# Routing stage of a graph and expert kernel: bulk slot one-hots, earlier y transposes, and a layer normalisation shared by two engines

**Trace summary.** How to read it: one execution, slowest core, us unless ns; L and a number is a source line. 1 busy time by engine, 2 the same in 40 slices (tenths; PEclk the granted TensorE clock), 3 DMA queues, 4 the chain that set the end, 5 groups by cost and what they waited for, 6 DMA issues and landing times. The chain is left out here.

```text
span 1129.0 us, 14790 instructions
## 1 busy us (share of the span) xinstructions
PE 828.1 (73%) x3636; PEld 530.9 (47%) x3636; DVE 706.4 (63%) x1899; ACT 494.7 (44%) x1198; POOL 558.7 (49%) x591
## 2 busy tenths in 40 slices
PE   4699357776777878767777675799967159999950
PEld 2366234443444444444444433344454148888840
DVE  7666448787787887878878788822265932222226
ACT  0233666565665656656566511121143024444410
POOL 2011677777777777777777504000000037777730
PEclk9899559899988898998889896999978569999985
DMA  5011754344333344344343300260011012322338
GB/s 170 14 48 48 189 178 108 109 108 110 107 108 109 108 109 108 107 110 110 107 110 109 87 0 1 88 222 0 1 50 67 0 47 94 94 94 94 94 120 267
DMA packets 66873, 107.36 MB, mean 95 GB/s; under 512 B 16473, under 2 KB 49262, under 8 KB 66798
## 3 DMA queue, kind: packets, MB, share of 16 engines
q0 software_dynamic: 25728, 71.99, 22.7%
q1 hardware_dynamic: 41070, 34.50, 9.6%
HBM read 88.73 MB, written 17.72 MB: 94 GB/s over the span
## 5 line engine op out<-in xcount | busy, mean ns | idle before, releaser
L600 POOL DMA_INDIRECT steps_rows<-node_table,plan_step_srcI x416 | 396.8, 954 | 135.5 <-issue 114.2
L970 PE MATMUL steps_psHome<-steps_rows,steps_hotHome 128*128 128x272 f32 x832 | 308.0, 481 | 64.4 <-DVE edges_home L756 33.9
L756 DVE TENSOR_TENSOR edges_home<-edges_home,steps_psHome 128x272 f32 x416 | 180.0, 433 | 96.9 <-PE steps_psHome L970 71.4
L970 PEld LDWEIGHTS steps_psHome<-steps_rows,steps_hotHome 128*128 128x128 f32 x832 | 151.7, 216 | 151.1 <-DVE edges_home L756 85.5
L644 ACT ACTIVATE steps_away<-plan_iota,plan_negRel 128x128 bf16<-128x128 f32 x416 | 132.0, 389 | 0.0
L835 DVE TENSOR_TENSOR steps_rows<-steps_rows,steps_psExp 128x1024 f32<-128x1024 f32 x104 | 126.3, 1214 | 0.3 <-ACT steps_psExp L671 0.3
L1705 POOL DMA_INDIRECT experts_xg<-x_rows,dense_gatherI x60 | 67.8, 1129 | 109.4 <-POOLq L1884 91.5
L679 ACT CAST steps_hotHome<-steps_hot 128x512 f32<-128x512 bf16 x104 | 64.2, 617 | 66.2 <-PE steps_psHome L970 66.2
L1712 POOL DMA_INDIRECT expert_rows<-experts_zo,dense_scatterI x60 | 59.6, 993 | 36.4 <-DVE experts_zo L1766 26.4
L251 PE MATMUL project_psQKV<-nodes_wqkv,project_xnT_ring 128*128 128x512 f32 (+1 forms) x200 | 69.9, 493 | 0.0
L647 ACT ACTIVATE steps_hot<-steps_away 128x512 bf16<-128x512 bf16 x104 | 65.5, 630 | 3.3
(11 more groups left out here) (301 smaller groups left out, 1267.8 us busy)
## 6 DMA issues: line engine op xcount, KB each, us to landing
steps_rows<-node_table,plan_step_srcI POOLq DMA_INDIRECT x416, 2.8
experts_z<-expert_rows SPq DMA_DIRECT2D x12, 512.0 KB, 8.8
node_table<-project_qkv SPq DMA_DIRECT2D x25, 132.0 KB, 1.7
edges_x_rows<-node_table SPq DMA_DIRECT2D x1, 3200.0 KB
edges_x_rows<-in_x_dram SPq DMA_DIRECT2D x1, 3072.0 KB
dense_xN<-in_x_dram SPq DMA_DIRECT2D x1, 3072.0 KB
dense_ew<-in_L_ffn_expert_w_dram SPq DMA_DIRECT2D x4, 768.0 KB
x_rows<-route_x SPq DMA_DIRECT2D x6, 512.0 KB, 2.9
```

The costliest lines, as they stand in the source:

```text
L600: pool.indirect_dma_start(rows[b % RING][:, s, 0:ROW], None, io["table"], bass.IndirectOffsetOnAxis(plan["srcI"][:, b * SB + s:b * SB + s ...
L756: nc.vector.tensor_tensor(h, h, psHome[(k * SB + s) % BANKS][:, 0:HOME], ALU.add).then_inc(home_added, 1)
L970: nc.tensor.matmul(psHome[(k * SB + s) % BANKS][:, 0:HOME], hotHome[:, s // G % 2, s % G, :], rows[k][:, s, :], start=True, stop=True).the ...
```

**Timings so far.**

| | before |
|---|---|
| time, median of 3 runs | 1130.13 us (1129.2 to 1131.16) |
| profiled execution: time, span | 1130.74 us, 1129.0 us |
| VectorE in the routing phase: first instruction, last | 816.98 us, 908.70 us |
| TensorE busy, granted clock, 817.00 to 861.70 us | 30.92 of 44.70 us, 0.77 |
| TensorE busy, granted clock, 861.70 to 890.00 us | 8.66 of 28.30 us, 0.67 |
| TensorE busy, granted clock, 890.00 to 912.00 us | 5.91 of 22.00 us, 0.50 |

**Reference program.**

```python
x = x + gnn(_layernorm(x), edge_index, ...)
features = _layernorm(x)                                   # 3125 x 256
rh = relu(features @ router_w1 + router_b1)                # 128 wide
expert_logits = softmax(rh @ router_w2 + router_b2)        # 6 experts
top_w, top_i = top_k(expert_logits, 2)
routing_weights = softmax(top_w)
# three dense layers of each expert; of these the two chosen are summed with routing_weights
x = x + combined
```

**Change tried.** The second half of each normalised chunk (tiles 2 and 3) is computed by ScalarE as `x * rstd - mean * rstd`; VectorE keeps tiles 0 and 1 and computes the product `ln_negmean`. VectorE takes a chunk's statistics ahead of the normalisation of the chunk before. Three chunks of `y` are transposed before the loop instead of two; the square root of a chunk is taken two chunks ahead; the logits of a chunk stand behind the transposes of the next. The one-hots of the slots are made by one comparison for `hi_hot` and five for `lo_hot`, with broadcast operands in bf16; ScalarE multiplies the 50 one-hots by their tile numbers, and the owner products run in two passes of 50, lane first, tile number second.

```diff
--- before.py
+++ after.py
@@ -1330,9 +1330,12 @@
     posI = a.sb("posI", [P, 2 * NT], I32)
     hiI = a.sb("hiI", [P, 2 * NT], I32)
     hiF = a.sb("hiF", [P, 2 * NT])
-    loF = a.sb("loF", [P, 2 * NT])
     lo1 = a.sb("lo_hot", [P, 2 * NT, P], BF16)
-    hi1 = a.sb("hi_hot", [P, 2 * NT, 2, SLOTC], BF16)
+    hi1 = a.sb("hi_hot", [P, 2, 2 * NT, SLOTC], BF16)
+    hiP = a.sb("hi_lane", [P, 2 * NT, SLOTC], BF16)
+    hi16 = a.sb("hi16", [P, 2 * NT], BF16)
+    lo16 = a.sb("lo16", [P, 2 * NT], BF16)
+    nm = a.sb("ln_negmean", [P, NT])
     owner = a.sb("owner", [P, 2, SLOTC])
     row = a.sb("row", [P, SLOTC])
     empty = a.sb("empty", [P, SLOTC])
@@ -1380,17 +1383,25 @@
     exp_ready = a.sem("exp_ready")
     hits_ready = a.sem("hits_ready")
     ranked = a.sem("ranked")
-    hot_ready = a.sem("hot_ready")
+    rstd_ready = a.sem("rstd_ready")
+    x2_scaled = a.sem("x2_scaled")
+    slot_ready = a.sem("slot_ready")
+    hi_ready = a.sem("hi_ready")
+    hiP_ready = a.sem("hiP_ready")
+    hiA_ready = a.sem("hiA_ready")
+    lo_ready = a.sem("lo_ready")
     owner_done = a.sem("owner_done")
     block = a.ctx.enter_context(nc.Block())
 
     chunks = [(m, m % 2, min(MC, NT - m * MC)) for m in range(CHUNKS)]
     HOTG = 10
+    XV = 2
 
     @block.sync
     def _(sp):
         for m, k, tiles in chunks:
             sp.wait_ge(x2_ready, m + 1)
+            sp.wait_ge(x2_scaled, min(m + 1, N // W))
             sp.dma_start(io["x2"][m * W:m * W + tiles * P, :].rearrange("(j p) d -> p j d", p=P), x2[:, k, 0:tiles, :]).then_inc(x2_out[k], 16)
         sp.wait_ge(x2_out[0], 16 * ((CHUNKS + 1) // 2))
         sp.wait_ge(x2_out[1], 16 * (CHUNKS // 2))
@@ -1441,18 +1452,39 @@
                 act.wait_ge(l_done, m - 1)
             nc.scalar.activation(rh[:, k, 0:tiles * P], psR[:, 0:tiles * P], ACT.Relu, bias=wts["rb1"][:, 0:1]).then_inc(r_relu, 1)
 
+        def scale_x2(m, k, tiles):
+            act.wait_ge(rstd_ready, m + 1)
+            if m >= 2:
+                act.wait_ge(x2T_done, (m - 1) * DC)
+                act.wait_ge(x2_out[k], 16 * (m // 2))
+            for j in range(XV, tiles):
+                t = m * MC + j
+                last = nc.scalar.activation(x2[:, k, j, :], xN[:, t, :], ACT.Identity, bias=nm[:, t:t + 1], scale=rs[:, t:t + 1])
+            if tiles > XV:
+                last.then_inc(x2_scaled, 1)
+
         shift_y(*chunks[0])
         shift_y(*chunks[1])
+        ln_std(*chunks[0])
+        shift_y(*chunks[2])
+        ln_std(*chunks[1])
+        scale_x2(*chunks[0])
         for m, k, tiles in chunks:
-            ln_std(m, k, tiles)
+            if m + 3 < CHUNKS:
+                shift_y(*chunks[m + 3])
+            copy_x2T(m, k, tiles)
             if m + 2 < CHUNKS:
-                shift_y(*chunks[m + 2])
-            copy_x2T(m, k, tiles)
+                ln_std(*chunks[m + 2])
+            if m + 1 < CHUNKS:
+                scale_x2(*chunks[m + 1])
             router_relu(m, k, tiles)
         act.wait_ge(arg_ready, 1)
         nc.scalar.activation(le[:], lg[:], ACT.Exp).then_inc(exp_ready, 1)
         act.wait_ge(arg_ready, 2)
         nc.scalar.activation(ew[:], dw[:], ACT.Exp).then_inc(exp_ready, 1)
+        act.wait_ge(hi_ready, 1)
+        for i in range(2 * NT):
+            nc.scalar.activation(hi1[:, 1, i, :], hi1[:, 0, i, :], ACT.Copy, scale=float(i + 1)).then_inc(hiA_ready, 1)
 
     @block.tensor
     def _(pe):
@@ -1467,6 +1499,7 @@
 
         def transpose_x2(m, k, tiles):
             pe.wait_ge(x2_ready, m + 1)
+            pe.wait_ge(x2_scaled, min(m + 1, N // W))
             for c in range(DC):
                 if m >= 1:
                     pe.wait_ge(x2T_ready, (m - 1) * DC + c + 1)
@@ -1491,23 +1524,30 @@
 
         transpose_y(*chunks[0])
         transpose_y(*chunks[1])
+        transpose_y(*chunks[2])
         for m, k, tiles in chunks:
             transpose_x2(m, k, tiles)
-            if m + 2 < CHUNKS:
-                transpose_y(*chunks[m + 2])
+            if m + 3 < CHUNKS:
+                transpose_y(*chunks[m + 3])
+            if m >= 1:
+                logits(*chunks[m - 1])
             router(m, k, tiles)
-            logits(m, k, tiles)
+        logits(*chunks[-1])
 
         pe.wait_ge(consts, 3)
         pe.wait_ge(hits_ready, 1)
         flat = hits[:].rearrange("p e j -> p (e j)")
         nc.tensor.matmul(psRank[:, 0:NEXP * NT], before[:], flat, start=True, stop=True)
         nc.tensor.matmul(psTot[:, 0:NEXP * NT], ones[:], flat, start=True, stop=True).then_inc(ranked, 1)
-        for g in range(2 * NT):
-            if g % HOTG == 0:
-                pe.wait_ge(hot_ready, g // HOTG + 1)
-            last = nc.tensor.matmul(psOwner[:, 0:2 * SLOTC], lo1[:, g, :], hi1[:, g, :, :].rearrange("p a c -> p (a c)"),
-                                    start=(g == 0), stop=(g == 2 * NT - 1))
+        pe.wait_ge(hiP_ready, 1)
+        for n in range(2):
+            for i in range(2 * NT):
+                if n == 0:
+                    pe.wait_ge(lo_ready, i // HOTG + 1)
+                else:
+                    pe.wait_ge(hiA_ready, i + 1)
+                last = nc.tensor.matmul(psOwner[:, n * SLOTC:(n + 1) * SLOTC], lo1[:, i, :], hiP[:, i, :] if n == 0 else hi1[:, 1, i, :],
+                                        start=(i == 0), stop=(i == 2 * NT - 1))
         last.then_inc(owner_done, 1)
 
     @block.vector
@@ -1531,7 +1571,7 @@
         c.mark(nc.vector.memset(reset[:, :, 0:1], 0.0))
         c.mark(nc.vector.tensor_scalar(valid[:], lane[:], float(NTAIL), None, ALU.is_lt))
 
-        for m, k, tiles in chunks:
+        def gather_stats(m, k, tiles):
             t0 = m * MC
             dve.wait_ge(yT_done, m + 1)
             for b in range(-(-tiles // 2)):
@@ -1547,14 +1587,26 @@
                 c.mark(nc.vector.bn_aggr(mv[:, j, :], st[:, j, :]))
             c.join()
             nc.vector.tensor_scalar(va[:, t0:t0 + tiles], mv[:, t0:t0 + tiles, 1], EPS, None, ALU.add).then_inc(var_ready, 1)
+
+        def normalize(m, k, tiles):
+            t0 = m * MC
+            t = slice(t0, t0 + tiles)
             dve.wait_ge(std_ready, m + 2)
-            c.link(nc.vector.reciprocal(rs[:, t0:t0 + tiles], sdv[:, t0:t0 + tiles]))
+            c.link(nc.vector.reciprocal(rs[:, t], sdv[:, t]))
+            c.link(nc.vector.scalar_tensor_tensor(nm[:, t], mv[:, t, 0], -1.0, rs[:, t], ALU.mult, ALU.mult))
+            apart(dve, rstd_ready)
             if m >= 2:
                 dve.wait_ge(x2T_done, (m - 1) * DC)
                 dve.wait_ge(x2_out[k], 16 * (m // 2))
-            for j in range(tiles):
+            for j in range(min(tiles, XV)):
                 last = nc.vector.tensor_scalar(x2[:, k, j, :], xN[:, t0 + j, :], mv[:, t0 + j, 0:1], rs[:, t0 + j:t0 + j + 1], ALU.subtract, ALU.mult)
             last.then_inc(x2_ready, 1)
+
+        gather_stats(*chunks[0])
+        for m in range(CHUNKS):
+            if m + 1 < CHUNKS:
+                gather_stats(*chunks[m + 1])
+            normalize(*chunks[m])
 
         dve.wait_ge(l_done, CHUNKS)
         over6 = lambda v: bcast(v.unsqueeze(2), [P, NT, NEXP])
@@ -1601,16 +1653,18 @@
         c.link(nc.vector.tensor_copy(posI[:], pos[:]))
         c.link(nc.vector.tensor_scalar(hiI[:], posI[:], 7, None, ALU.arith_shift_right))
         c.link(nc.vector.tensor_copy(hiF[:], hiI[:]))
-        c.link(nc.vector.scalar_tensor_tensor(loF[:], hiF[:], -float(P), pos[:], ALU.mult, ALU.add))
+        c.mark(nc.vector.scalar_tensor_tensor(lo16[:], hiF[:], -float(P), pos[:], ALU.mult, ALU.add))
+        c.mark(nc.vector.tensor_copy(hi16[:], hiF[:]))
+        c.join()
+        apart(dve, slot_ready)
+        c.link(nc.vector.tensor_tensor(hi1[:, 0, :, :], bcast(iota16[:, 0:SLOTC].unsqueeze(1), [P, 2 * NT, SLOTC]),
+                                       bcast(hi16[:].unsqueeze(2), [P, 2 * NT, SLOTC]), ALU.is_equal))
+        apart(dve, hi_ready)
+        nc.vector.tensor_scalar(hiP[:], hi1[:, 0, :, :], lane[:, 0:1], None, ALU.mult).then_inc(hiP_ready, 1)
         for g in range(0, 2 * NT, HOTG):
-            for i in range(g, g + HOTG):
-                c.mark(nc.vector.tensor_scalar(hi1[:, i, 1, :], iota16[:, 0:SLOTC], hiF[:, i:i + 1], float(i + 1), ALU.is_equal, ALU.mult))
-            c.join()
-            for i in range(g, g + HOTG):
-                c.mark(nc.vector.tensor_scalar(lo1[:, i, :], iota16[:], loF[:, i:i + 1], None, ALU.is_equal))
-            c.mark(nc.vector.tensor_scalar(hi1[:, g:g + HOTG, 0, :], hi1[:, g:g + HOTG, 1, :], 0.0, lane[:, 0:1], ALU.is_gt, ALU.mult))
-            c.join()
-            apart(dve, hot_ready)
+            t = slice(g, g + HOTG)
+            nc.vector.tensor_tensor(lo1[:, t, :], bcast(iota16[:].unsqueeze(1), [P, HOTG, P]),
+                                    bcast(lo16[:, t].unsqueeze(2), [P, HOTG, P]), ALU.is_equal).then_inc(lo_ready, 1)
         c.link(nc.vector.tensor_tensor(past_[:], bcast(tileNo[:].unsqueeze(2), [1, ETILES, NEXP]),
```

**Forecast.** TensorE's own order was to bound the loop; 6.5 us gained there, 3.4 lost to the late start and 1.1 gained in the one-hots were put at about 3.5 together: 1126.6 us, between 1122.5 and 1130.5.

**Outcome.** Run time went down by 1.2%.

The changed kernel takes 1116.18 us (median of 4 runs, 1115.05 to 1117.18), beside 1130.39 us for the kernel before in the same rounds (4 runs). The ratio is 0.9875, 95% interval 0.986 to 0.989: about 14 us faster, where 3.5 had been forecast and the range ended at 1122.5 us.

What follows compares the result with a forecast made beforehand.

Steps and rivals of the forecast that it cites:

- that ring of engines: Routing loop before the change: ScalarE takes a chunk's root only behind the previous chunk's Relu; VectorE stood 4.12 us; 6.4 us a chunk.
- TensorE's own order: Bound left in the routing loop: x2 transposes, wait for the y shift behind the Relu, y transposes, logits, router.
- the six then take about 32 us: Six routing chunks up to the logits' first reader: about 32 us instead of 38.5, 6.5 less.
- hardly less than before: Routing chunks while y work remains: about 6.5 us each, against 6.4 us each in the kernel before.
- The strongest case for a slower kernel: Routing loop: TensorE stays at its lower clock, 2 us more on three chunks, kernel 1133 us; slower had chance 0.12.
- The late start: Start of routing: first normalisation now follows the second chunk's statistics, so the loop begins 3.4 us later.
- the 1 ns a column: VectorE's one-hots: estimated from 300 columns in 0.47 us; 3.1 us for 3000 columns, 6.9 for 6400.
- sixty products at 0.12 us each, 7.1 us: Owner products behind the last comparison: ten of the first pass and fifty of the second remain, ending at 905.6 us.
- 6.5 us for the loop: Gain claimed for six routing chunks, before the late start; routing was to net about 2.5 to 3 us.
- 1.1 for the one-hots: One-hots and owner products: end only 1.1 us sooner, because the two passes became serial.

**Why the prediction was wrong.**

The main cause of the gain of 14 us is the new order of work in the routing loop: a coming chunk's root, normalisation and x2 transposes no longer wait for the Relu and the logits of the chunk before. That brought the six intervals from the Relu of one chunk to that of the next from 38.23 to 26.36 us together. The one-hots and their products gave 4.95 us more, in the traces; the first Relu, 2.24 us later, took a part back. With the old one-hots put back in the new loop the kernel took 1121.26 us, beside 1130.79 us before, so the loop is worth 9.5 of the 14 us.

**The mechanism held.** The forecast named the wait of VectorE for a square root that stood behind the Relu, said that the change takes root and scaling out of that ring of engines that wait for each other in turn, and left TensorE's own order as the bound. With root and scaling put behind the Relu again, and nothing else changed, the stretch from the phase's start to the reader of the logits took 57.02 us, where it was 56.83 before, and the kernel 1125.67 us: nothing was left of the loop's net gain. With the logits alone put back directly behind their router product it took 1122.17 us. The two losses, 9.5 and 6.0 us, sum to more than the gain: each puts work back into the same ring, and in each run the clock fell near the loop's end. The first run is also harsher than the old order, as ScalarE's scaling is new with the change. The root alone behind the Relu was not run, nor were the third chunk of y ahead of the loop and VectorE's earlier statistics taken back alone: how the gain is shared among these moves is not shown.

**The size of the loop was wrong: the step "the six then take about 32 us".** The forecast gave 6.5 us to each of three chunks with y work (shift and transposes of a later chunk's y) and 4.5, 4.5 and 3 to the last three, 31.5 in sum. They took 5.89, 5.89, 4.59 and 3.72, 3.89, 2.38. The 32 us missed by 5.6. The third chunk, 1.9 us of it, has a single tile of y to shift and transpose, and was charged as a full one. The other 6.5s, 0.6 us too long each, were put at "hardly less than before", where the mean chunk had taken 6.4 us. That mean holds two chunks of 7.85 and 7.71 us with TensorE partly at its lower clock (0.77 from 834 to 840 us, 0.72 from 850 to 856 us), where now the clock was 1.00 from 837 us on. For the last three, 2.0 us too long together, the forecast gave no working. The strongest case for a slower kernel, a TensorE that stays at its lower clock, did not come: the only router product that was slow at all took 2.34 us, where 3.11 had been read before.

**How much of it is the clock.** In the old order with TensorE kept busy by fillers, at clock 1.00, a full chunk took 6.30 us and the six 35.24. So of the 11.87 us between 38.23 and 26.36, 2.99 are to be had by the clock alone, and 8.88 are the new order at the same clock. The clock is not independent of the order: in the run with the Relu first it was 1.00 through four waits of TensorE of 1.90 us each and then fell to 0.57 behind 863 us, and one chunk took 7.79 us; in the old order with fillers in the waits it was 1.00 from 835.50 to 868.20 us. The Trainium skill (TensorE: Matmul & The Clock Gate, "HAM oscillation — how this bites in real kernels") says of a kernel whose products wait for DMA that the clock falls back to its lower level in the waits, so that each next group of products starts slow. The runs agree in that filled waits went with a higher clock, but here the products behind the first waits were not slow.

**The late start was charged too high.** 3.4 us were set for statistics that now run ahead of the first normalisation. That normalisation began 12.27 us behind the phase's first instruction (830.54 - 818.27), where it was 9.29 before (826.27 - 816.98): 2.98 us later. The first Relu came only 2.24 us later, as the router product ahead of it took 2.34 us instead of 3.11.

**The halved scaling was not a cause.** With all four tiles of a chunk scaled by VectorE the kernel took 1116.98 us, the same within 0.8 us; VectorE runs ahead of TensorE and waits 7 us at the loop's end. The forecast had put no price on it.

**The one-hots: VectorE's part was right, the products' was not.** The comparisons were forecast at 11.9 us behind the low parts and took 889.87 - 878.04 = 11.83. There was luck in that: the 1 ns a column leaned on a row of 300 columns in 0.47 us that was read as a comparison, and that row is a broadcast product in f32, of 1.57 ns a column; measured were 3.28 us for 3000 columns, 1.09 ns each. The step that failed is "sixty products at 0.12 us each, 7.1 us". The owners were read 893.22 - 889.87 = 3.35 us behind the last comparison: fifty products of 60 columns took 2.68 us, 0.054 each, at a granted clock of 0.50, where ten of 120 columns took 1.18 us, 0.118 each, at the same clock. Without the length of the last product of each group (0.234 and 0.305 us) that is 0.050 and 0.097 us from one start to the next. So here a product cost by its columns, and splitting one of 120 into two of 60 about halved each. The Trainium skill (TensorE: Matmul & The Clock Gate, "Back-to-back issue gap") gives the gap of a single product at the lower clock, weight loads apart, as columns divided by 1.2 GHz, which would be 50 ns for 60 columns and 100 ns for 120; the trace agrees. In one pass of 120 columns the kernel took 1113.61 us, and the stretch was 1.74 us shorter: that is what the second pass costs, where the forecast had 5.9.

The forecast's own terms, 6.5 us for the loop, -3.4 for the late start and 1.1 for the one-hots, sum to 4.2, which it put at about 3.5; the traces show 14.8. Loop 5.6, late start 1.2 and products 3.8 are the 10.6 us between the two.

**What to carry to other kernels.**

In a loop whose engines wait for each other in turn, list for each in-order engine what stands ahead of the instruction that the next engine waits for; work for the next chunk that needs nothing of this one belongs into the wait, not behind it. Here that was worth 8.9 us at the same clock. Price the chunks one by one, at both clock levels, instead of by a mean of before. Before work is shared out to a second engine, see whether the first one waits: here it did, and sharing gave nothing.

**What was not expected of the hardware.**

- A product of 60 columns with weights of its own followed the one before it after 0.054 us at a granted clock of 0.50, on average, though each of the fifty weight loads lasts 0.128 us in the trace: one after the other they would have taken 6.4 us, so they overlapped. Whether load or product sets the pace at 60 columns no run shows.
- Fifty ScalarE scalings of 60 columns took 7.22 us, 0.144 each, though each lasts 0.236; the estimate had been 0.23 each. The Trainium skill (ScalarE: Activation LUTs, "What ACT_TABLE_LOAD costs") says that activations in a row overlap by about 93 ns; 0.236 - 0.144 = 0.092 us agrees.
- On VectorE the broadcast bf16 comparison took 3.28 us for 3000 columns, 1.09 ns each, and the product by a lane number on the same 3000 took 1.00 us, a third of that. The Trainium skill (VectorE: DVE Perf Modes, "What auto-detection actually checks") asks that every tensor be 16-bit with step 1 or -1 for a doubled rate; the operand broadcast along its last axis has no such step, and the trace agrees. No run has the same comparison without a broadcast, and the two instructions also differ in how many tensors they read.
